# Renumbering the rows of two DRAM tables in an MoE and attention kernel

## What was changed

Row number `tile * 128 + partition + 1` becomes `partition * 16 + tile + 1`, and the two views follow it. In a store or load of four tiles, a partition's four rows of 1 KB then lie side by side in DRAM, with 16 KB between partitions; before, they were four pieces 128 KB apart. The order of tokens in the expert lists, the blocks and the number of gathered and scattered rows stay.

```diff
-    put("token1", P * np.arange(T)[None, :] + p[:, None] + 1)
+    put("token1", np.arange(T)[None, :] + T * p[:, None] + 1)
...
-        xn_t = xn_dram.rearrange("(i p) d -> p i d", p=P)
-        y_t = [y[0:SLOTS, :].rearrange("(k i p) d -> k p i d", k=K, p=P) for y in y_dram]
+        xn_t = xn_dram.rearrange("(p i) d -> p i d", p=P)
+        y_t = [y[0:SLOTS, :].rearrange("(k p i) d -> k p i d", k=K, p=P) for y in y_dram]
```

## The computation

```python
x = x + 0.5 * ffn(layernorm(x))     # x: (4, 512, 256) float32, 2,048 tokens
x = x + lightning_attention(layernorm(x))
x = x + 0.5 * ffn(layernorm(x))

def ffn(x):                          # E, K = 12, 3; hidden 640
    probs = softmax(x @ Wr + br)
    top_vals, top_idx = top_k(probs, K)
    ew = softmax(top_vals)
    for e in range(E):
        sel = top_idx == e
        w_e = sum(where(sel, ew, 0)) / max(sel.sum(), 1)
        h = relu(x @ w1[e] + b1[e]) @ w2[e] + b2[e]
        out = out + sel.any(-1)[..., None] * (w_e * h)
    pooled = out.mean(axis=1)        # over the 512 tokens of a batch element
    phi = sigmoid(relu(pooled @ Wp1 + bp1) @ Wp2 + bp2)
    return out * (1 - 0.8 * (phi > 0.7)[:, :, None])
```

## The kernel as it stood

| | |
|---|---|
| median of 3 runs | 756.43 us |
| profiled execution | 755.52 us, span 753.7 us |
| TensorE busy | 623.0 us (83%) |
| VectorE busy | 461.8 us (61%) |
| GpSimd busy | 322.7 us (43%) |
| ScalarE busy | 304.4 us (40%) |
| chain that ended last | TensorE 62%, VectorE 14%, issue 7%, ScalarE 6%, DMA 6% |
| DMA packets | 109,223, mean 119 GB/s; 29,184 of them from 512 B to under 2 KB |
| loads of `expert_rows` | 24 of 512 KB, of which the first call's take 8.7 us and the second's 6.6 us to land (medians) |
| stores of `xn_rows` | 8 of 512 KB, 7.2 us to land (median) |

### Profiler output for the unedited kernel

How to read it: one execution, slowest core, us unless ns; L and a number is a source line. 1 busy time by engine, 2 the same in 40 slices (tenths; PEclk the granted TensorE clock), 3 DMA queues, 4 the chain that set the end, 5 groups by cost and what they waited for, 6 DMA issues and landing times.

```text
span 753.7 us, 20548 instructions
## 1 busy us (share of the span) xinstructions
PE 623.0 (83%) x7404; PEld 553.9 (73%) x7405; DVE 461.8 (61%) x993; ACT 304.4 (40%) x892; POOL 322.7 (43%) x282
## 2 busy tenths in 40 slices
PE   1413677999999999759999997437999999999994
PEld 1312667999999997557888886236889999999954
DVE  6988897444444443358899988982444444444553
ACT  2959976344433442013232232334344333444400
POOL 1603244677777753011101000413467777777320
PEclk9999998999999999759999998556999999999995
DMA  9994423564444441910000000307344444444863
GB/s 296 375 386 108 152 72 65 139 161 121 110 115 118 125 106 50 326 64 2 2 0 0 0 1 2 113 7 192 95 116 113 112 119 118 125 113 111 236 198 111
DMA packets 109223, 90.02 MB, mean 119 GB/s; under 512 B 68608, under 2 KB 97792, under 8 KB 108800
## 3 DMA queue, kind: packets, MB, share of 16 engines
q1 hardware_dynamic: 97856, 58.58, 28.1%
q0 software_dynamic: 11328, 30.95, 13.5%
HBM read 52.27 MB, written 21.76 MB: 98 GB/s over the span
## 4 chain that ended last, share of the span: by engine, by line
PE 62%; DVE 14%; issue 7%; ACT 6%; DMA 6%; SPq 3%; POOL 1%; ACTq 1%; DVEq 1%; POOLq 0%
PE PS L882 61%; ACT A L789 2%; DVE W L1281 2%; SPq L491 2%; DMA xn_rows<-A 1%; ACT A L667 1%; DMA A<-expert_rows 1%; DMA X<-x 1%; DVE A L1334 1%; ACT A L770 1%; DVE A L1537 1%; ACT W L675 1%; DMA expert_rows<-A,place 1%; DVE A L1679 1%; DVE A L1344 1%
## 5 line engine op out<-in xcount | busy, mean ns | idle before, releaser
L882 PE MATMUL PS<-A,W 128*128 128x128 f16 (+1 forms) x3796 | 251.4, 229 | 24.1 <-DVE W L1281 16.6
L882 PEld LDWEIGHTS PS<-A,W 128*128 (+1 forms) x3796 | 242.6, 108 | 31.5 <-DVE W L1281 18.1
L789 ACT ACTIVATE A<-PS,b1s 128x128 f32<-128x128 f32 x600 | 161.5, 390 | 225.0 <-PE PS L882 225.0
L882 PE MATMUL PS<-W,A 128*128 (+1 forms) x1898 | 238.8, 282 | 3.2 <-DVE A L1537 2.7
L882 PEld LDWEIGHTS PS<-W,A 128*128 128x128 f16 (+1 forms) x1898 | 192.1, 104 | 30.0 <-issue 2.2
L580 POOL DMA_INDIRECT A<-xn_rows,token x118 | 166.1, 1408 | 110.5 <-DVE token L1478 55.1
L1535 DVE CAST A<-A 128x1280 f16<-128x1280 f32 x58 | 48.2, 831 | 203.1 <-ACT A L789 195.9
L597 POOL DMA_INDIRECT expert_rows<-A,place x118 | 120.3, 1019 | 111.6 <-DVE A L1545 93.3
L882 PE MATMUL PS<-A 32*128 32x128 f32 (+3 forms) x1248 | 71.7, 286 | 25.1 <-ACT A L770 22.0
L1537 DVE TENSOR_TENSOR A<-A 128x1280 f16<-128x1280 f32 x58 | 86.6, 1493 | 2.0
L882 PEld LDWEIGHTS PS<-A 32*128 32x128 f32 (+3 forms) x1248 | 57.3, 152 | 37.1 <-DVE A L1445 18.9
(11 more groups left out here) (178 smaller groups left out, 421.2 us busy)
## 6 DMA issues: line engine op xcount, KB each, us to landing
W<-w SPq DMA_DIRECT2D x24, 640.0 KB, 10.3
A<-expert_rows SPq DMA_DIRECT2D x12, 512.0 KB, 8.7
W<-expert_rows SPq DMA_DIRECT2D x12, 512.0 KB, 6.6
xn_rows<-A SPq DMA_DIRECT2D x8, 512.0 KB, 7.2
A<-b SPq DMA_DIRECT2D x2, 1536.0 KB, 8.3
X<-x SPq DMA_DIRECT2D x4, 512.0 KB, 6.1
out<-X SPq DMA_DIRECT2D x8, 256.0 KB, 2.5
A<-xn_rows,token POOLq DMA_INDIRECT x118, 2.9
```

Source lines behind the costliest of these rows:

```text
L789: return nc.scalar.activation(into[q][:, (c * W + u) * P:(c * W + u + 1) * P], hidden(q, c)[:, u * P:(u + 1) * P], ACT.Relu, bias=b1s[:, b ...
L882: return nc.tensor.matmul(out_, l, r, start=start, stop=stop_, skip_group_check=True)
```

## Forecast, written ahead of the run

The prediction took the first combine to be bound by DMA transfers. Savings of 2 to 3 us there, 0.5 us at the first stores and 0.5 us at the end summed to 3 to 4 us, giving 753 us, from 746 to 759 us.

## Measured

New time over old: 0.9951, so close to no change.

The kernel after takes 752.40 us (median of 12 runs, 748.07 to 755.91); the kernel before, run beside it, takes 755.66 us (12 runs, 750.7 to 758.06). The ratio is 0.9951, with a 95% interval from 0.9931 to 0.9971: a gain of 2.2 to 5.2 us. The profiled execution after took 752.36 us, with a span of 750.5 us (before 755.52 us, span 753.7 us). Packets fell from 109,223 to 96,935; the 90.02 MB stayed.

What follows compares the result with a forecast made beforehand.

Steps and rivals of the forecast that it cites:

- first combine: After the first expert stage: twelve loads of 6.29 MB, on the path and bound by transfers, get 2 to 3 us shorter.
- 389 GB/s or a little over: Rate expected for the 6.29 MB of loads after the first expert stage in 4 KB pieces, about 16 us.
- start-up: Some 2 us added to about 16 us of transfer for the loads after the first expert stage.
- first stores: First call's four stores, 2.1 MB, on the path behind weight loads: a tenth of 5.4 us, 0.5 us, saved.
- last combine: At the end, only the first load, 4.04 us, is on the path; 0.5 us saved.
- What stayed hidden: Second call's stores, eight loads under its blocks, and gathers and scatters with unchanged 1 KB rows were claimed hidden.
- feared slow memory pattern: 4 KB pieces 16 KB apart stretch loads and exposed gathers and scatters by a quarter: about 6 us more, 762 us; slower-by-over-1% chance 0.09.
- forecast sum of 3 to 4 us: Whole kernel: total saving from the loads and stores on the path, claimed to be under half a per cent.

## Looking back

### Why the prediction was right, and where a step was off

The forecast was 753 us, from 746 to 759 us, within 1% as the likeliest; the measured time is 752.40 us against 755.66 us, ratio 0.9951 (0.9931 to 0.9971).

**Main cause.** The gain comes from the loads of the expert table in the first combine: in 4 KB pieces instead of 1 KB pieces the same 6.29 MB arrive at 408 instead of 348 GB/s, and the stretch from the first load's issue to the last addition shrinks from 22.00 to 19.74 us. With the view of these loads changed alone the kernel took 751.56 us, against 756.19 us for the kernel before beside it, ratio 0.9932 (0.9904 to 0.9959), and that stretch 19.89 us. With all the rest of the change and the old loads it took 755.27 us, ratio 0.9987 (0.9964 to 1.0011), and the stretch 21.83 us. With the full change, but each load cut into two transfers of every second tile, the same DRAM addresses were read in 1 KB pieces: 756.99 us, and the rate was back at 353 GB/s. Part of that loss is a first addition that came 1.6 us later with the doubled transfers; the rate was taken after it. Cut into two transfers of neighbouring tiles, in 2 KB pieces, the kernel took 754.24 us at 393 GB/s. So it is the size of the pieces, not the table's layout in DRAM.

**The first combine: right, its size partly by luck.** The forecast put this stretch on the path, bound by transfers and not by the 1.24 us additions, and expected 2 to 3 us from it; it gave 2.26 us. Its rate, "389 GB/s or a little over", came from a stretch of weight loads and stores, where half of the weight bytes travel in 2,560 byte pieces; the loads reach 408. At that rate 6.29 MB need 15.4 us instead of the forecast 16.2 us, but start-up took 2.9 us instead of 2 us: the two errors cancel in the 18.3 us from the first issue to the last landing (forecast 18 us). At the very end the additions count after all: the last one starts 0.2 us after its load landed, right behind the addition before it.

The Trainium skill, page "DMA: Bandwidth & Descriptors", section Specifications, names 512 B and over as enough for line rate, and about 358 GB/s as the limit of HBM per core, half of a stack's 716 GB/s that two cores share. Here the rate still rises well above 512 B: pieces of 1 KB reach 348 to 353 GB/s, of 2 KB 393 and of 4 KB 408 to 414. This kernel's one core also goes beyond 358 GB/s.

**The first stores: the step that failed.** The forecast gave the four stores of the first call, which work on VectorE waits for, a tenth of 5.4 us, 0.5 us, for going in larger pieces. The runs gave nothing: the last store was issued 2.0 us earlier and landed no earlier, after 12.3 us instead of 10.2 us. The 9.18 us that the forecast read off the chain end before that landing. The work behind the stores begins at 50.49 us instead of 50.39 us, and at 50.59 us with the stores and the numbering changed alone. Between 37 and 49.5 us the queue carries 386 GB/s against 389 with the DMA engines fully busy in both: fewer pieces for the stores didn't raise the queue's rate, and the weight loads in the same queue are unchanged. The runs don't tell whether it is the weight loads' own pieces or another bound that holds the rate there.

**The last combine: mis-sized.** The forecast counted 0.5 us for the first of the four loads at the end, the only one on the path; it takes 3.79 us instead of 4.04 us, 0.25 us less (3.87 us with the loads changed alone). TensorE's pooling after it was shorter too in the profiled execution, 10.50 us against 11.67 us. The pieces don't set this: it took 11.70 us with the loads alone changed, in the same 4 KB pieces, and 12.33 us with everything else changed. The windows over the start of the pooling, first of the kernel before and then of the kernel after, show the granted clock (PEclk, third number from the end):

```profile
core 0: us, PE busy (x) PEld busy (x) DVE busy (x) ACT busy (x) POOL busy (x), PEclk, DMA share, GB/s
730.30:732.00 1.70, 1.66 (x15) 1.66 (x15) 1.23 (x1) 0.00 (x0) 0.00 (x0) 1.00 1.10 354
732.00:734.00 2.00, 2.00 (x15) 2.00 (x14) 1.75 (x2) 0.00 (x0) 0.00 (x0) 0.69 0.42 129
734.00:736.00 2.00, 2.00 (x11) 2.00 (x11) 0.70 (x1) 0.00 (x0) 0.00 (x0) 0.50 0.00 0
```

```profile
728.20:730.00 1.80, 1.75 (x16) 1.75 (x16) 1.27 (x2) 0.00 (x0) 0.00 (x0) 1.00 0.97 371
730.00:732.00 2.00, 2.00 (x20) 2.00 (x19) 2.00 (x2) 0.00 (x0) 0.00 (x0) 0.98 0.16 59
732.00:734.00 2.00, 2.00 (x11) 2.00 (x11) 0.41 (x1) 0.00 (x0) 0.00 (x0) 0.50 0.00 0
```

In both the clock falls from 1.00 (2.4 GHz) to 0.50 (1.2 GHz) during the pooling; in the profiled execution of after it fell when more of the 64 instructions were done (36 against 30 by the end of the second row), and six instructions at half clock, 11 in 2 us, are most of the difference.

**What stayed hidden: right.** Gathers land in 2.9 us (median) before and after, the last scatter of the first call in 2.41 us before and after, though the rows of neighbouring tokens are now 16 KB apart. The eight loads that run under the second call's blocks stayed hidden too: their additions, from 719.12 us before and from 717.29 us after, follow VectorE's own previous instruction without a wait for a load. The feared slow memory pattern, which would have made 762 us, didn't occur: the new layout is read at 408 GB/s.

**What stays open.** The 2.26 and 0.25 us that the traces give to the loads make 2.5 us, in the lower part of the measured 2.2 to 5.2 us. The difference of the two medians is 3.3 us. The forecast sum of 3 to 4 us was thus met by the medians and not by its three terms (first combine, first stores, last combine), and as far as the runs show, that is luck. (Its upper end, 4 us, would be 0.53%, not under half a per cent.) With the view of the loads changed alone the traces give 2.3 us, but the medians differ by 4.6 us, with an interval from 3.1 to 7.3 us; at least 0.8 us of that isn't located. Single executions can't locate it: the stretch from the second call's token table to the first of 24 matmuls on a constant that TensorE runs ahead of its combine took 213.5 us before, 212.3 us after, 213.4 us with the loads alone and 209.8 us with all but the loads, a spread larger than the change.

### What to carry to other kernels

Where a bulk load is on the path and the DMA engines are busy throughout, count its pieces: a numbering of rows that puts a partition's rows side by side raised this one's rate by 17% at no other price that the runs show, since indices made from a constant table follow for free. Don't count on it for a transfer that shares its queue with others: stores in four times larger pieces, between weight loads, brought nothing here. Take the gain only for transfers that something waits for: here that was 6.29 MB of the 16.8 MB whose pieces grew, plus a first load at the end, so 17% came to half a per cent. Splitting each load into two transfers had its own price at the start, about 1 us or more.

### What the runs showed of the hardware that wasn't expected

In the steady loads of the first combine, pieces well above 512 B still cost something each. At 16 engines, 348 GB/s is 47 ns per 1 KB piece and engine, and 408 GB/s is 161 ns per 4 KB piece; four 1 KB pieces are 188 ns, so three saved pieces are worth 27 ns, about 9 ns each (an estimate from these rates). With the loads in 2 KB pieces, 393 GB/s is 83 ns per piece: one piece saved is worth 11 ns from 1 KB to 2 KB and 6 ns from 2 KB to 4 KB. The Trainium skill, page "DMA: Bandwidth & Descriptors", section "Why small descriptors are slow (HBM only)", tells of a fixed cost per packet of about 3 cycles; the direction agrees with these runs, which don't show a cost in cycles.

Twice as many transfers of half the size moved the first addition from 5.4 to 5.7 us after the first issue (pieces of 1 KB and 4 KB) to 6.6 us (2 KB pieces) and 7.1 us (1 KB pieces). Why, the runs don't show.
